# First layer's scores computed from the projections' own layout, two heads at a time on 64 rows each, without pack transfers

## What was changed

- The first layer no longer uses `pack` as the goal of transfers. ScalarE and VectorE write the projections' high and low parts there directly (`qk_view`), an item's in one of two buffers in turn, and the transfers of this layer fall away.
- A new function `scores_of_two` computes the scores of two heads in one call: one head on the rows 0 to 63, the other on the rows 64 to 127, each into a bank of its own, with three matmuls for each half of the positions instead of two. The two heads' matmuls take turns.
- It waits until the exponentials of the head just before the pair are done, so that both banks are free.
- The waits of ScalarE before it writes a projection, and the place on the SyncE queue where two loads are issued, change accordingly.
- `PLAN` is in another order throughout (its first lines stand in the diff; the rest are left out).

```diff
@@ -79,118 +79,118 @@
 PLAN = """
-*cT0 k0a *k0 +q0 *xT0 k0b q0a rms0 *k1 q0b v0a *v0 *xT1 sumsq0 *cT1 v0b q1a q1b
-s0 e0
-s1 k1a sumsq1 k1b e1 rms1
-s2 e2 t0
-s3 t1 v1a *q1 *k2 *v1 v1b k2a rep0 a0 t2 a1 e3
-s4 inv0 k2b t3
...
+k0a +k0 *cT0 +q0 *xT0 *v0 k0b q0a sumsq0 q0b v0a *xT1 *k1 rms0 *cT1 v0b
+s0
+s1 q1a q1b e0 sumsq1 k1a e1 k1b *v1
+s2 t0 t1
+s3 *k2 *q1 e2 v1a v1b e3 k2a a0 a1 inv0 t2 t3
+s4
...
@@ -258,7 +258,7 @@
 
 def pack_count(i, r):
 
-    per = {L0: 4, SA: 3, CA: 3}
+    per = {L0: 0, SA: 3, CA: 3}
     return sum(per[ITEMS[m][0]] for m in range(i + 1) if r < pack_row_groups(ITEMS[m][0]))
 
 
@@ -478,9 +478,13 @@
         def weights(name):
             return [wide(x, name) for x in piece_dest(name)]
 
+        def qk_view(i):
+
+            if ITEMS[i][0] == L0:
+                return pack[:, i % 2, 0:4 * CU * S].rearrange("p (n c t) -> p n c t", n=4, c=CU)
+            return nat
+
         def pack_view(i):
-            if ITEMS[i][0] == L0:
-                return pack[:, i % 2, 0:3 * 4 * S].rearrange("p (n h t) -> p n h t", n=3, h=4)
             return pack[:, i % 2, :].rearrange("p (n h t) -> p n h t", n=2, h=8)
 
         def wait_packed(eng, i):
@@ -589,27 +593,20 @@
                     dst = pack_view(i)
                     d = HEAD[layer]
                     both = ("q", i) in JOB and JOB[("q", i)] <= JOB[e[1]] and JOB[("k", i)] <= JOB[e[1]]
-                    if layer != L0 and not both:
+                    if e[1] == ("q", 0):
+                        sp.dma_start(X[1][:, :, :], x_v[1]).then_inc(s_x[1], 16)
+                        load_piece(NEARLY + NSTAGE - 1)
+                    if layer == L0 or not both:
                         continue
                     sp.wait_ge(s_job_done, JOB[e[1]] + 1)
                     wait_from(sp, s_scores, G0[i - 1] if i >= 2 else 0)
                     for r in range(pack_row_groups(layer)):
                         src = nat[r * d:(r + 1) * d, :, :, :]
                         to = slice(2 * r, 2 * r + 2)
-                        if layer == L0 and kind == "q":
-                            moves = [(dst[0:d, 0, to, :], src[:, 0]), (dst[d:2 * d, 0, to, :], src[:, 1])]
-                        elif layer == L0:
-                            moves = [(dst[0:d, 1:3, to, :], src[:, 2:4]), (dst[d:2 * d, 1:3, to, :], src[:, 3:1:-1])]
-                        else:
-
-                            moves = [(dst[n * d:(n + 1) * d, :, to, :], src[:, pick])
-                                     for n, pick in enumerate((slice(0, 3, 2), slice(0, 4, 3), slice(1, 3)))]
+                        moves = [(dst[n * d:(n + 1) * d, :, to, :], src[:, pick])
+                                 for n, pick in enumerate((slice(0, 3, 2), slice(0, 4, 3), slice(1, 3)))]
                         for a, b in moves:
                             sp.dma_start(a.bitcast(F32), b.bitcast(F32)).then_inc(s_pack[r], 16)
-                    if e[1] == ("q", 0):
-
-                        sp.dma_start(X[1][:, :, :], x_v[1]).then_inc(s_x[1], 16)
-                        load_piece(NEARLY + NSTAGE - 1)
                 elif e[:2] == ("ln", "stats") and e[2] == 2:
                     sp.wait_ge(s_fin, 2 * TB)
                     load_rows(2)
@@ -717,10 +714,29 @@
                                      [s[:, c, :] for s in wt], g == 0 and c == 0, g == NG - 1 and c == CU - 1)
                     mm.then_inc(s_y, 1)
 
+            def scores_of_two(g, i, c):
+
+                if c == 0:
+                    pe.wait_ge(s_job_done, max(JOB[("q", i)], JOB[("k", i)]) + 1)
+                wait_from(pe, s_exp, g)
+                qk = qk_view(i)
+                for t in range(TB):
+                    for n, (a, b) in enumerate(PARTS):
+                        for r in range(2):
+                            rows = slice(r * HEAD[L0], (r + 1) * HEAD[L0])
+                            mm = pe.matmul(scores_ps[r][:, t * S:(t + 1) * S], qk[rows, a, c, t * P:(t + 1) * P],
+                                           qk[rows, 2 + b, c, :], start=n == 0, stop=n == 2)
+                            if t == TB - 1 and n == 2:
+                                mm.then_inc(s_scores, 1)
+
             def scores(g):
                 i = item_of(g)
                 layer = ITEMS[i][0]
                 j = g - G0[i]
+                if layer == L0:
+                    if j % 2 == 0:
+                        scores_of_two(g, i, j // 2)
+                    return
                 per = P // HEAD[layer]
                 c, r = divmod(j, per)
                 if c == 0:
@@ -730,13 +746,8 @@
                 bank = scores_ps[g % 2]
                 for t in range(TB):
                     into = bank[:, t * S:(t + 1) * S]
-                    if layer == L0:
-                        lhs = pk[:, 0, slot, t * P:(t + 1) * P]
-                        pe.matmul(into, lhs, pk[:, 1, slot, :], start=True, stop=False)
-                        mm = pe.matmul(into, lhs, pk[:, 2, slot, :], start=False, stop=True)
-                    else:
-                        mm = pe.matmul(into, pk[0:96, 0, slot, t * P:(t + 1) * P], pk[0:96, 1, slot, :],
-                                       start=True, stop=True)
+                    mm = pe.matmul(into, pk[0:96, 0, slot, t * P:(t + 1) * P], pk[0:96, 1, slot, :],
+                                   start=True, stop=True)
                 mm.then_inc(s_scores, 1)
 
             def transpose_probs(g):
@@ -820,9 +831,11 @@
                 if kind in ("q", "k"):
                     i = name[1]
                     layer = ITEMS[i][0]
-                    if i:
+                    if layer == L0:
+                        wait_from(act, s_scores, G0[i - 1] if i >= 2 else 0)
+                    elif ITEMS[i - 1][0] != L0:
                         wait_packed(act, i - 1)
-                    hi = nat[:, 0 if kind == "q" else 2, :, :]
+                    hi = qk_view(i)[:, 0 if kind == "q" else 2, :, :]
                     if layer == L0:
                         ins = act.activation(hi, two(bank), ACT.Copy)
                     else:
@@ -1034,7 +1047,7 @@
                     i = name[1]
                     layer = ITEMS[i][0]
                     at = 0 if kind == "q" else 2
-                    hi, lo = nat[:, at, :, :], nat[:, at + 1, :, :]
+                    hi, lo = qk_view(i)[:, at, :, :], qk_view(i)[:, at + 1, :, :]
                     if layer == L0:
                         ins = dve.tensor_tensor(lo, two(bank), hi, ALU.subtract)
                     else:
```

More of the change, by code:

```diff
@@ L81 @@
 PLAN = """
-*cT0 k0a *k0 +q0 *xT0 k0b q0a rms0 *k1 q0b v0a *v0 *xT1 sumsq0 *cT1 v0b q1a q1b
-s0 e0
-s1 k1a sumsq1 k1b e1 rms1
-s2 e2 t0
-s3 t1 v1a *q1 *k2 *v1 v1b k2a rep0 a0 t2 a1 e3
-s4 inv0 k2b t3
-s5 e4 q2a a2 e5 q2b +v2 nv0 t4
-s6 a3 t5 e6 k3a
-s7 +wo1 out0 k3b a4 e7 *wo0 v2a v2b a5 t6
-s8
[L92 to L162, removed]
-s80 e79 t77 q15a e80
-s81 t78 inv13 a77
-s82 t79 e81 q15b rep13 a78
@@ L166 @@
[L166 to L184, removed]
+k0a +k0 *cT0 +q0 *xT0 *v0 k0b q0a sumsq0 q0b v0a *xT1 *k1 rms0 *cT1 v0b
[4 more added lines that the diff above has]
+s4
+s5 *v2 rms1 e4 k2b q2a a2 e5 q2b t4 a3 rep0 +wo1 t5 nv0
+s6
+s7 out0 a4 e6 k3a *wo0 k3b inv1 e7 v2a a5 v2b rep1
+s8
+s9 e8 t6 *q2 wo0.0 e9 q3a q3b a6 t7 t8
+s10
+s11 *q3 e10 v3a v3b a7 nv1 rep2 t9 t10 a8 wo0.1 k4a
@@ new lines @@
+s12 e11 +k3 *v3
+s13 e12 inv2 k4b out1 q4a e13 q4b a9 wo1.0 q5a t11
+s14 a10 q5b wo1.1
+s15 e14 t12 a11 nv2 v4a e15 v4b t13 t14 rep3
+s16 out2 e16 a12 k5a
+s17 k5b a13 a14 rep4 t15 t16 inv3 e17 e18 wo2.0 e19 a15
+s18 k6a
+s19 k6b t17 wo2.1 a16 +k4
+s20 nv3 a17 e20
+s21 out3 t18 t19 q6a e21 q6b e22 inv4 a18
+s22
+s23 v5a v5b wo3.0 t20 a19 t21 wo3.1 e23 +wo2 nv4 a20
+s24 *q4 q7a t22
+s25 q7b v6a a21 rep5 e24 inv5 t23 e25 v6b out4 k7a +wo3
+s26 +v4 k7b wo4.0 a22 e26 t24 a23 nv5 wo4.1 t25 out5 rep6 e27
@@ new lines @@
+s27 v7a v7b a24 +v5 wo5.0 +q5
+s28 e28
+s29 wo5.1 t26 a25 inv6 e29 sa0.0 sa0.1 t27 a26
+s30 q8a q8b k8a e30 k8b nv6 t28 t29 out6
+s31 mask.sa0 zero0.0 *k5 a27 v8a zero0.1 inv7 e31 v8b a28 rep7 +cT2.0 wo6.0 a29
+s32 t30
+s33 t31 wo6.1 e32 e33 q9a
+s34 q9b a30 e34 zero1.0
+s35 nv7 a31 t32 zero1.1 k9a e35
+s36 out7 t33 e36
+s37 a32 k9b res.sa0 t34 a33 wo7.0 e37
+s38
+s39 t35 wo7.1 inv8 +wo4 e38 a34 e39 rep8 t36 v9a
+s40 v9b sa1.0 e40 res.sa1 t37
+s41 a35 a36 sa1.1
+s42 +wo5 t38 a37 t39 e41 e42 q10a q10b
@@ new lines @@
+s43 t40 rep9 a38 a39
+s44 nv8 e43 t41 e44 out8 k10a
+s45 t42 k10b *k6 a40 t43 a41 e45 wo8.0 +q6 wo8.1
+s46
+s47 e46 a42 t44 t45 mask.sa1 inv9 v10a e47 a43
+s48 v10b e48 +v6 k11a a44
+s49 t46 k11b t47 a45 e49 t48 a46 nv9
+s50 a47
+s51 out9 q11a e50 t49 q11b
+s52 wo9.0 a48
+s53 e51 t50 wo9.1 ln0.stats +q7 v11a
+s54 a49 e52
+s55 e53 t51 e54 a50 ln0.center ln0.rsqrt e55 t52 v11b
+s56 k12a ln0.scale t53 rep10 e56 inv10 a51 a52 t54
+s57 k12b ca0.0
+s58 a53 e57 t55 t56 a54 ca0.1 nv10
+s59 a55 e58 t57 a56
@@ new lines @@
+s60 e59 e60 t58 q12a q12b a57
+s61 out10
+s62 +k7 t59 v12a e61 e62 v12b t60 e63
```

(55 more changed lines are left out.)

## What the kernel has to compute

```python
def _L0_xattn_ref(hidden_states, key_value_states, wq, wk, wv, wo, norm_w):
    var = jnp.mean(jnp.square(hidden_states), axis=-1, keepdims=True)
    normed = hidden_states * jax.lax.rsqrt(var + EPS) * norm_w
    b, q_len, _ = hidden_states.shape
    def split_heads(x):
        return x.reshape(b, -1, N_HEADS, D_KV).transpose(0, 2, 1, 3)
    q = split_heads(normed @ wq)
    k = split_heads(key_value_states @ wk)
    v = split_heads(key_value_states @ wv)
    scores = jnp.einsum('bhqd,bhkd->bhqk', q, k)
    attn = jax.nn.softmax(scores.astype(jnp.float32), axis=-1).astype(scores.dtype)
    ctx = jnp.einsum('bhqk,bhkd->bhqd', attn, v)
    ctx = ctx.transpose(0, 2, 1, 3).reshape(b, q_len, N_HEADS * D_KV)
    return hidden_states + ctx @ wo
```

## The kernel as it stood

| what | before |
|---|---|
| time, median of 3 (lowest to highest) | 464.63 us (464.32 to 465.52) |
| the profiled execution: own time, span of its slowest core | 464.92 us, 463.1 us |
| spans of the 8 cores | 458.9 to 463.1 us |
| TensorE busy (matmul / weight load) | 438.3 us (95%) / 419.1 us (90%) |
| VectorE, ScalarE, GpSimd busy | 304.0, 283.6, 128.1 us |
| moved by DMA | 59.34 MB, mean 128 GB/s |
| chain that ended last | TensorE 87%, DMA 4%, VectorE 3%, ScalarE 2% |

### One profiled run, no edit

How to read it: one execution, slowest core, us unless ns; L and a number is a source line. 1 busy time by engine, 2 the same in 40 slices (tenths; PEclk the granted TensorE clock), 3 DMA queues, 4 the chain that set the end, 5 groups by cost and what they waited for, 6 DMA issues and landing times.

```text
span 463.1 us, 9202 instructions; the slowest of 8 cores (458.9 to 463.1 us)
## 1 busy us (share of the span) xinstructions
PE 438.3 (95%) x3288; PEld 419.1 (90%) x3288; DVE 304.0 (66%) x704; ACT 283.6 (61%) x721; POOL 128.1 (28%) x165
## 2 busy tenths in 40 slices
PE   5789999999999999999999999999999999999990
PEld 5689999999999999998999998999989989898980
DVE  2368656675666867778789668878998666251226
ACT  3338775566666857677868766887698663322220
POOL 3232240002204063320653322252363224040002
PEclk9789999999999999999999999999999999999996
DMA  8987973876536263616281548037443460000001
GB/s 203 274 232 186 259 204 105 223 183 205 138 92 173 75 180 97 173 58 171 70 223 51 140 111 218 1 79 196 108 144 92 140 225 1 0 1 0 36 11 46
DMA packets 25197, 59.34 MB, mean 128 GB/s; under 512 B 3776, under 2 KB 4544, under 8 KB 25152
## 3 DMA queue, kind: packets, MB, share of 16 engines
q1 hardware_dynamic: 25152, 58.76, 46.7%
HBM read 32.53 MB, written 1.05 MB: 72 GB/s over the span
## 4 chain that ended last, share of the span: by engine, by line
PE 87%; DMA 4%; DVE 3%; ACT 2%; SPq 1%; issue 1%; DVEq 0%; ACTq 0%
PE job L271 47%; PE out L271 13%; PE probsT L627 9%; PE scores L271 5%; PE probsT L271 4%; PE scores L738 3%; PE job L627 3%; DMA rows_sb<-in_acts 2%; DMA pack<-nat 2%; PE scores L735 2%; PE scores L736 1%; SPq L608 1%; ACT probs L870 1%; ACT nat L827 0%; ACT region L808 0%
## 5 line engine op out<-in xcount | busy, mean ns | idle before, releaser
L271 PE MATMUL job<-region,ring 128*128 128x256 f32 x960 | 129.3, 289 | 5.5 <-DVE ring L922 3.2
L271 PEld LDWEIGHTS job<-region,ring 128*128 128x128 f32 x960 | 122.0, 195 | 6.5 <-DVE ring L922 3.4
L271 PE MATMUL out<-pT_hi,region 128*128 128x256 f32 x384 | 85.9, 289 | 0.0
L879 ACT ACTIVATE pT_hi<-probsT 128x512 fp32r<-128x512 f32 x96 | 57.6, 603 | 38.8 <-PE probsT L627 29.1
L922 POOL TENSOR_TENSOR ring<-stage,ring 128x1024 fp32r<-128x1024 f32 x23 | 55.0, 2402 | 92.1 <-ACT ring L810 92.1
L1104 DVE TENSOR_TENSOR pT_lo<-probsT,pT_hi 128x512 fp32r<-128x512 f32 x96 | 65.6, 685 | 22.0 <-ACT pT_hi L879 21.3
L870 ACT ACTIVATE probs<-scores,neg_max 128x256 f32<-128x256 f32 x128 | 59.9, 481 | 12.3 <-DVE neg_max L1091 12.2
L271 PEld LDWEIGHTS out<-pT_hi,region 128*128 128x128 f32 x384 | 65.5, 189 | 0.5
L627 PE MATMUL probsT<-ident,probs 128*128 128x128 f32 x384 | 57.0, 272 | 0.6 <-DVE pT_lo L1104 0.5
L271 PE MATMUL job<-ring,region 128*128 128x256 f32 x384 | 51.9, 290 | 3.1 <-DVE ring L922 3.1
L271 PE MATMUL out<-pT_lo,region 128*128 128x256 f32 x192 | 54.0, 281 | 0.0
(11 more groups left out here) (133 smaller groups left out, 737.7 us busy)
## 6 DMA issues: line engine op xcount, KB each, us to landing
stage<-in_w SPq DMA_DIRECT2D x46, 512.0 KB, 4.4
pack<-nat SPq DMA_DIRECT2D x128, 128.0 KB, 2.4
pack<-nat SPq DMA_DIRECT2D x32, 256.0 KB, 4.7
stage<-in_acts SPq DMA_DIRECT2D x5, 512.0 KB, 5.8
rows_sb<-in_rows SPq DMA_DIRECT2D x3, 768.0 KB, 7.0
x<-in_x SPq DMA_DIRECT2D x2, 512.0 KB, 9.2
rows_sb<-in_w SPq DMA_DIRECT2D x2, 512.0 KB, 13.3
out<-x SPq DMA_DIRECT2D x4, 256.0 KB, 2.0
```

What stands on the lines that cost most here:

```text
L271: mm = pe.matmul(out, lhs[a], rhs[b], start=first and n == 0, stop=last and n == 2)
L879: act.activation(pT[0][:, g % 2, :, :], two(probsT_ps[g % 2]), ACT.Copy).then_inc(s_pT_hi, 1)
```

## Expected

The prediction took TensorE to bound the first layer's steady part and to starve earlier. It summed 464.6 - 1.2 (scores) - 2.5 (wait) + 0.7 (exponentials) = 461.6 us and predicted 461.5, range 454 to 472 us.

## Measured

Change in run time: -1.4%.

The changed kernel takes 458.15 us, the kernel before on the same chip 464.74 us: a ratio of 0.9858 (95% interval 0.9843 to 0.9873), 6.6 us less. The prediction was 461.5 us. Some executions, of the kernel before as of the changed one, show a lower TensorE clock on one die and take longer (495.65 us in one of five here), and all times and ratios leave them out. The profiled execution took 458.43 us, its slowest core's span is 456.6 us; the spans of the eight cores run from 453.5 to 456.6 us, where they ran from 458.9 to 463.1.

What follows compares the result with a forecast made beforehand.

Steps and rivals of the forecast that it cites:

- Faster at all: Whole kernel: 461.5 us predicted from 464.6; chances 0.56 faster, 0.14 same, 0.30 slower.
- The wait for V's piece: Start of the first layer: splitting V's piece before the second K piece closes most of a 3.2 us wait, 2.5 us saved.
- The transfers' landing saves little: Pack transfers leave the queue, but TensorE mostly computes other jobs meanwhile, so little is saved; no size given.
- Scores 1.2 us shorter: First layer's scores: side-by-side halves save 3.8 us, entering and leaving the layout costs 2.6 us, so 1.2 us less.
- The halves do overlap: Score matmuls on two sets of 64 rows run side by side: 11.5 us instead of 15.4; otherwise about 473 us.
- the term for entering and leaving the 64-row layout: Around 16 score calls: 0.16 us each time if the pipeline empties, 5.2 us over 32 times; about half expected, 2.6 us.
- Exponentials giving back 0.7 us: First layer's scores: two heads need both banks free, so exponentials may hold TensorE up, 0.7 us allowed back.
- Nothing for the rest: Later layers: their new order of steps was allowed no gain or loss.

## Review

### Why the prediction was right in direction and wrong in size

**The main cause.** The change made the kernel 6.6 us faster (ratio 0.9858) because TensorE stands and runs slowly less in the first 45 us: 5.3 us over its usual steps instead of 10.2, medians of the cores. The largest single part is the place of V's weight piece in the order. Before, ScalarE, which takes its work in program order, waited 4.67 us for the end of the first Q projection, wrote it, and only then rounded V's piece (22.80 us), and TensorE stood 3.05 us for that:

```profile
22.30 0.60 ACT L827 ACTIVATE nat<-job 128x512 fp32r<-128x512 f32 x1 [4.67 <-PE job L271]
22.80 1.05 ACT L810 ACTIVATE ring<-rows_sb 128x1024 fp32r<-128x1024 f32 x1
...
25.32 4.43 PE L271 MATMUL job<-ring,region 128*128 128x256 f32 x24 [3.05 <-DVE ring L922]
```

After, the piece is rounded at 17.06 us, while that projection runs, and V's projection follows without a wait:

```profile
17.06 1.06 ACT L821 ACTIVATE ring<-rows_sb 128x1024 fp32r<-128x1024 f32 x1 [3.16 <-DMA rows_sb<-in_w]
...
20.26 3.02 PE L271 MATMUL job<-ring,region 128*128 128x256 f32 x24
```

With V's piece put back behind the first Q projection in the changed kernel, and nothing else, TensorE waited 3.1 us again and 4.5 us of the gain were lost (0.9955 of the time before). But the order did not pay without the layout. With the same order of the start in the old layout the kernel took 463.4 and 464.2 us beside 465.2 to 467.5, because TensorE, earlier now, stood 2.85 us for a transfer into `pack`. The new order with the old layout throughout took 474.5 us in the one time there is; the new layout with the old order took 484.3 us (1.038). So neither half carried the gain alone in the forms tried, and neither theory, order alone or layout alone, holds. Two things were not tried: an order of the start made for the old layout, with the next item's scores moved behind their transfers, and the earlier place of the two loads on the SyncE queue by itself.

**Faster at all: right.** The forecast of 3.1 us less was right in direction, and the kernel gained about twice that. Of the 5.8 us between the medians of the cores' spans, 4.9 lie in the start, 1.05 at the end, 0.5 in the second and third layer and 0.3 ahead of the first projection, less 0.7 lost in the rest of the first layer and 0.2 in the feed-forward; the slowest core, which sets the time, gained 0.7 us more.

**The wait for V's piece: right mechanism, too small a term.** This is the step that failed. The prediction took 2.5 us for closing most of the 3.2 us wait, and the start as a whole gained 4.9 us. It sized the wait by its length alone and left out the clock, which the profile of before showed: granted 0.75 of full from 20 to 30 us, around the wait, where the changed kernel has 1.00. Adding up the steps in the traces up to 45 us (median of the cores), TensorE's waits of over 0.5 us fell from 6.9 to 3.4 us, and what the projections' matmuls lose at the lower of the two clock levels (1.2 instead of 2.4 GHz) from 2.7 to 1.3 us: 3.5 and 1.4 us, the 4.9. With V's piece back in its late place the waits are 5.6 us and the slow steps 2.8 again, 3.7 us more in the start for a wait of 3.1 us: the wait is followed by slow matmuls, so it costs more than its length. The 3.2 us that the prediction read is moreover the wait ahead of the first projection, which stays (2.5 us after); V's own was 3.05 us, so that by luck this slip cost the sum nearly nothing.

**"The transfers' landing saves little": wrong as an estimate of the change.** It was true of the old order, where other projections were put in while a transfer was under way: no wait of the first layer's scores for a transfer shows among TensorE's waits of before, on the slowest core. It left out that the transfers stood in the way of the better order. The run with the better start in the old layout shows the price: the wait goes to the landings (3.4 us in three waits) and the start still loses 9.4 us. In the three runs that moved the start's order in the old layout, the wait that was removed came up again one place further on: with V's piece alone moved up (0.9975), 2.2 us at the next projection; with x of the second element moved up too (0.9991), 1.9 us at the first exponentials; with the sum of squares moved up as well, 2.85 us at a transfer.

**Scores 1.2 us shorter: wrong.** The halves do overlap, as the prediction took to be likelier: pairs of matmuls 0.12 us apart, 0.90 us for a pair of heads, and 1.25 us if the two heads are issued one head after the other, which cost about 4.4 us in all (0.9953 against 0.9858). But the term for entering and leaving the 64-row layout was taken at half of 0.16 us a time, 2.6 us in all (32 times 0.16 us are 5.1 and not 5.2 us, which changes nothing). By the starts of the matmuls (median of all calls after 60 us) the step into a call is 0.21 us instead of 0.12, its first pair takes 0.22, the step out 0.21, and the first step of a projection or product behind it 0.22: about 0.1 us extra each, 0.38 us a call and 6.1 us in all. So 12 matmuls with these edges cost 1.09 us, against 0.96 us before, and 16 calls cost about 2 us more, not 1.2 us less. Behind 45 us the first layer lost only 0.7 us more than before (3.7 instead of 3.0 us over the usual steps), so other steps there gained. The Trainium skill says of this (TensorEngine Tiling (Array Packing), Key Properties) that different tiles can run in parallel and that changing the tiling mode drains the engine. The trace agrees with the first by two matmuls in each 0.12 us step, and fits the second by the four longer steps, though it does not show what lengthens them.

**Exponentials giving back 0.7 us: not seen as a loss.** On the slowest core TensorE's wait for the first layer's exponentials is 0.9 us in total, as before. That is the new order's work: with the new layout in the old order TensorE waited 13.3 us for them in nine places.

**Nothing for the rest: 1.5 us missed.** The span behind the last matmul is 1.05 us shorter, though VectorE does the same there in the same time; the last store lands 2.1 us after it is issued and not 3.1. DMA in the end of the span, before and after (median us to landing of the two last stores; ahead of it, before, the packets of an instruction queue):

```profile
q14 instruction: 1, 0.01, 0.5%
...
out<-x SPq DMA_DIRECT2D x2, 256.0 KB, 2.6
```

```profile
out<-x SPq DMA_DIRECT2D x2, 256.0 KB, 2.1
```

All five kernels with the new order's end show 10.6 to 10.8 us behind the last matmul, all five with the old one's 11.5 to 11.9, whatever their layout. So it belongs to the new order of the later steps. The traces show one thing that goes with it: in the five with the old end, on all 40 cores, one packet of 8 KB of instructions is fetched 1.6 to 1.8 us after the last store is issued, while that store is still under way; in the five with the new end there is none on any core. That this fetch holds up the end would fit, but no run tried it. The second and third layer gained 0.5 us, which no run isolates.

### What to carry to other kernels

A wait in a starved start is not worth its own length: here it cost the slow matmuls behind it too (3.7 us in the start for a wait of 3.1), and when it was closed the next one in line could show up, so follow the whole chain (pieces, norms, exponentials, transfers) up to where the engine stays full before putting a number on it. A copy that costs nothing where it is hidden may still be the reason why a better order can't be used; judge a change of layout together with the order that it permits. Small groups of row-tiled matmuls can pay for every entry and exit, here 0.38 us a call, about as much as issuing the heads in turn gave (0.35): count the edges as well as the matmuls.

### What the runs showed of the hardware that was not expected

- Four matmuls' steps around each visit to the 64-row layout are about 0.1 us longer each (0.21, 0.22, 0.21, 0.22 us against 0.12).
- Issued one head after the other, 12 matmuls on 64 rows took 1.25 us and not 12 times 0.12, 1.44 us, plus the edges, so some of them overlapped there too (three pairs, by the starts, less than 0.01 us apart); why was not tried.
- The same last store of 256 KB landed 2.1 or 3.1 us after its issue, alike on all cores of a program to some 0.3 us, with the same VectorE steps ahead of it; the longer time goes with one packet of instructions fetched while it was under way.
